# Attention over 2304 pixels: six more key blocks of the third query block are turned by VectorE and carried over device memory

## The chip, the cores and the metric

One core of one Trainium2 chip runs the whole program. The metric is the device time of one execution in microseconds. Below, TensorE is PE in the profile, VectorE is DVE, ScalarE is ACT, GpSimd is POOL, SyncE is SP; PEld is TensorE's weight load.

## What is computed

A non-local block over 8 images of 256 channels and 48 x 48 = 2304 pixels, float32:

```python
x_theta = conv1x1(x, w1, b1)          # 256 -> 128 channels
x_phi = conv1x1(x, w2, b2)
x_g = conv1x1(x, w3, b3)
x_g = x_g.reshape(B, -1, C_MID)       # (2304, 128) by reshape, not transpose
x_theta = x_theta.reshape(B, -1, C_MID)
x_phi = x_phi.reshape(B, C_MID, -1)
att = jnp.einsum('bnc,bcm->bnm', x_theta, x_phi)
att = jax.nn.softmax(att, axis=-1)
y = jnp.einsum('bnm,bmc->bnc', att, x_g)
y = y.reshape(B, C_MID, H, W)
x_last = conv1x1(y, w4, b4)
return x + x_last
```

## The kernel before

**Precision.** Most products are made from two float32r halves: a value is rounded to `_hi`, the remainder goes to `_lo`, and `three` issues hi x hi, hi x lo, lo x hi (L486, L487, L488). So each tile of probabilities needs a rounding copy (ScalarE) and a subtraction that makes the remainder (VectorE or GpSimd).

**Steps and blocks.** The 2304 queries of an image are 18 blocks of 128. A step handles GROUP = 3 query blocks against all 18 key blocks; there are 6 steps an image, 48 in all. Every step is an unrolled loop `for t in range(BLOCKS)` of 18 blocks t on each engine, and each engine executes its instructions in program order. In step s the engines do these together:

- the *scores of step s+1*: two units of 384 columns at each of t = 0 to 5, one at t = 6 to 11; VectorE copies two units (768 columns) from PSUM to `prob` and takes the maximum (L829); TensorE may be two such copies ahead;
- the *exponentials of step s+1* in thirds (`PARTS`) of a row of 2304 (L686), query block 0 at t = 3, 4, 5, block 1 at 6, 7, 8, block 2 at 13, 14, 15;
- the *weighing of step s*: `weigh(key)` at t = key + LAG with LAG = 4, the last four keys in the next step.

**Turning the probabilities.** Weighing needs them with keys on partitions. Query blocks 0 and 1 (`MOVED` = 2) are turned in 32x32 squares by VectorE (`turn_span`, L862, one third at each of t = 4 to 9) and the squares are moved to their partitions by DMAs from SP and ScalarE's queue (L303, L312, L316, L712). Query block 2 is turned in two ways. Its key blocks 0 to 11 are transposed by TensorE against `ident` into PSUM (`ps_t`, L612), in pairs at even t. Its key blocks 12 to 17 (the last third, `LATE_PART` = 2) are turned in squares by VectorE (`turn_late`, L871) at t = 16, written as a whole to the device memory tensor `p_rows` (`send_late`, L325), and read back in the next step in four DMAs (`fetch_late`, L332) that put the squares in place.

**Pairs.** Key blocks 2k and 2k+1 are pair k. At t = 2k ScalarE rounds query block 2's pair (L759 from PSUM for k < LATE_PAIR = 6, L764 from SBUF from there on, with a wait on `late_back` at the first of those), at t = 2k+1 it rounds the moved blocks' pair (L768). At t = 2k+1 VectorE makes the remainder of query block 2's pair (L855 from PSUM, L852 from SBUF) and GpSimd that of the moved blocks (L463). TensorE weighs pair k from t = 2k + 4 on, and waits for both remainders.

**Projections of the next image.** One 384-pixel chunk of x in each of steps 0, 1, 3, 4, two in step 2, none in step 5 and none for the last image. They take t = 12 to 14 (and 15 to 17): theta (L494), phi, g. GpSimd rounds x (L421, L428) at t = 3 and 5 (and 7 and 9), and theta's remainder at t = 12. In step 4 phi is split at t = 8, 10, 12, 14, 16, 17 (VectorE L818, GpSimd L445). g goes over device memory too (`g_rows`): chunks are stored as they come (L343) and loaded in six parts (L354).

**SP's queue.** SP waits and issues in program order. In one step: chunks of x (L290), at s = 0 the parts 2 to 5 of g (part 0 and 1 have been issued in the step before), the fetch of `p_rows`, the moves for the next step (with a wait on the turns), the load of x for the residual (L295), the store of g, the send of `late`.

Of the kernel before, what the change touches and what calls it, by code (L numbers as in the profile page):

```python
# [27 lines left out]
P = 128  # L28
# [5 lines left out]
def nonlocal_block(nc, x, w1t, b1, w2t, b2, w3t, b3, w4t, b4, out):  # L34
# [39 lines left out]
    UNITS_AT = {t: [u for u in range(STEP_UNITS) if unit_tick[u] == t] for t in range(T_PROJ)}  # L74
    DUBS_AT = {t: [u // 2 for u in UNITS_AT[t] if u % 2] for t in range(T_PROJ)}
    EXP_FROM = (3, 6, 13)
    EXP_ORDER = ((0, 1, 2), (0, 1, 2), (2, 0, 1))
    EXP_AT = {EXP_FROM[q] + i: (q, EXP_ORDER[q][i]) for q in range(GROUP) for i in range(PARTS)}
    assert all(EXP_FROM[q] > unit_tick[UNITS * (q + 1) - 1] for q in range(GROUP))
    LATE_THETA = 3  # L80
# [10 lines left out]
    SPAN = BLOCKS // PARTS  # L91
    SPAN_COLS = SPAN * QUAD
    MOVED = 2
    LATE_PART = PARTS - 1
    LATE_BLOCK = LATE_PART * (BLOCKS // PARTS)
    LATE_PAIR = LATE_BLOCK // PAIR
    LATE_SPAN = 16
    TURN_AT = {4 + q * PARTS + k: (q, k) for q in range(MOVED) for k in range(PARTS)}
    ALONE = 2
    MOVES = (QUADS + ALONE) * QUADS  # L100
# [9 lines left out]
    with ExitStack() as ctx:  # L110
        def sb(name, shape, dt=F32):
            return ctx.enter_context(nc.sbuf_tensor(name, shape, dt))
# [6 lines left out]


        g_rows = nc.dram_tensor("g_rows", [P, BLOCKS, 2, MID], F32, kind="Internal").ap()
        p_rows = nc.dram_tensor("p_rows", [P, QUADS, SPAN, QUAD], F32, kind="Internal").ap()
        ident = sb("ident", [P, P])
        ones = sb("ones", [P, 1, MID])
        w1 = sb("w1", [P, KC, MID])
# [22 lines left out]
        row_sum = sb("row_sum", [P, GROUP])  # L148
        inv_sum = sb("inv_sum", [P, 2, GROUP])
        quads = sb("quads", [P, MOVED, QUADS, BLOCKS, QUAD])  # L150
        late = sb("late", [P, QUADS, SPAN, QUAD])
        pt_hi = sb("pt_hi", [P, RING, GROUP, QUADS, PAIR, QUAD], F32R)
        pt_lo = sb("pt_lo", [P, RING, GROUP, QUADS, PAIR, QUAD], F32R)
        y_t = sb("y_t", [P, COLS])
# [123 lines left out]
        def has_next(s, last):  # L278
            return not (last and s == STEPS - 1)
# [5 lines left out]
        def _(sp):  # L285
# [33 lines left out]

            def send_late(steps_before):  # L320

                sp.wait_ge(late_turned, steps_before + 1)
                if steps_before:
                    sp.wait_ge(late_back, 16 * QUADS * steps_before)
                sp.dma_start(p_rows, late[:, :, :, :]).then_inc(late_sent, 16)  # L325

            def fetch_late(steps_before, s):

                sp.wait_ge(late_sent, 16 * (steps_before + 1))
                run_cols = SPAN * QUAD  # L330
                for b in range(QUADS):
                    sp.dma_start(prob[b * QUAD:(b + 1) * QUAD, s % 2, MOVED, LATE_BLOCK * MID:].rearrange("p (r x) -> p r x", r=QUADS),  # L332
                                 bass.AP(p_rows.tensor, b * run_cols,
                                         [[QUADS * run_cols, QUAD], [QUAD * QUADS * run_cols, QUADS], [1, run_cols]])
                                 ).then_inc(late_back, 16)
# [45 lines left out]
            def step(n, s, first=False, last=False):  # L381
                row, next_row = IMAGE * n, IMAGE * (n + 1)
                for c, _t in proj_chunks(s, last):
                    load_chunk(n + 1, c, next_row)
                if s == 0 and not first:
                    for part in range(2, GPARTS):
                        load_g(n, part)
                fetch_late(STEPS * n + s, s)
                if has_next(s, last):
                    move_first(STEPS * n + s + 1, (s + 1) % STEPS)  # L390
                    if s == STEPS - 1:
                        load_g(n + 1, 0)
                    move_both(STEPS * n + s + 1, (s + 1) % STEPS)
                    if s == STEPS - 1:
                        load_g(n + 1, 1)
                load_res(n, s, row)
                for c, _t in proj_chunks(s, last):
                    store_g(n + 1, c)
                if has_next(s, last):
                    send_late(STEPS * n + s + 1)  # L400
# [391 lines left out]
        def _(dve):  # L792
# [70 lines left out]
                                    prob[:, s % 2, q, k * PART:(k + 1) * PART].rearrange("p (t b e) -> p t b e", t=SPAN, b=QUADS)  # L863
                                    ).then_inc(span_turned, 1)

            def turn_late(steps_before, s):

                dve.wait_ge(probs_ready, GROUP * PARTS * steps_before + MOVED * PARTS + 1)
                if steps_before:
                    dve.wait_ge(late_sent, 16 * steps_before)  # L870
                nc.vector.transpose(late[:, :, :, :].rearrange("p b t a -> p t b a"),  # L871
                                    prob[:, s % 2, MOVED, LATE_BLOCK * MID:].rearrange("p (t b e) -> p t b e", t=SPAN, b=QUADS)
                                    ).then_inc(late_turned, 1)

            def output(n, s, k, src):
# [40 lines left out]
            def step(n, s, first=False, last=False):  # L916
# [3 lines left out]
                for t in range(BLOCKS):  # L920
                    if t == 0:
                        for c, at in proj_chunks(s - 1, last):
                            if at + 3 == BLOCKS:
                                rest_of_g(n + 1, c)
                    if has_next(s, last):
                        if t == 0 and not first:
                            dve.wait_ge(lo0_ready, PAIRS * g_step)
                        for d in DUBS_AT.get(t, ()):
                            scores(STEP_DUBS * (g_step + 1), (s + 1) % STEPS, d)
                    if t == T_SUM:  # L930
                        dve.wait_ge(probs_ready, GROUP * PARTS * (g_step + 1))
                        if not first:
                            dve.wait_ge(inv_ready, g_step)
                        nc.vector.tensor_reduce(row_sum[:, :], part_sum[:, s % 2, :, :], AX.X, ALU.add
                                                ).then_inc(sums_ready, 1)
                        dve.wait_ge(sums_ready, g_step + 1)
                        nc.vector.reciprocal(inv_sum[:, s % 2, :], row_sum[:, :]).then_inc(inv_ready, 1)
                    if t % PAIR == 1:
                        rest_of_probs(g_step, s, t // PAIR)
                    if t in TURN_AT and has_next(s, last):  # L940
                        if t == min(TURN_AT):
                            dve.wait_ge(block_moved, 16 * MOVES * (g_step + 1))
                        turn_span(g_step + 1, s + 1, *TURN_AT[t])
                    if t == LATE_SPAN and has_next(s, last):
                        turn_late(g_step + 1, s + 1)
                    if t == 2 and first:
                        turn_late(0, 0)
                    if t == T_LO and not first:
                        rest_of_y(g_step, s - 1)
                    if t - 1 in T_OUT and not first:  # L950
                        output(pn, ps_, T_OUT.index(t - 1), ps_o)
                    for c, at in proj:
                        if t == at:
                            theta_chunk(n + 1, c)
                        if t == at + 3:
                            rest_of_g(n + 1, c)
                    if s == SPLIT_STEP and not last:
                        for c in PHI_AT.get(t, ()):
                            split_phi(n + 1, c)
# [24 lines left out]
```

## Time and profile before

| | before |
|---|---|
| median of 3 runs | 1307.36 us (1305.08 to 1310.01) |
| the profiled execution | 1306.0 us, its span 1304.2 us |
| mean granted TensorE clock | 0.995 of full speed |
| PE busy | 1246.4 us, 96% |
| PEld busy | 1201.6 us, 92% |
| DVE busy | 1094.6 us, 84% |
| ACT busy | 908.2 us, 70% |
| POOL busy | 806.1 us, 62% |
| DMA, share of 16 engines | SP's queue 57.0%, ScalarE's queue 10.0% |

Busy shares are means over 48 steps that differ: in the trace, step 0 of the fifth image starts at 683.5 us, the steps behind it at 709.8, 735.3, 764.3, 789.7, 816.4 and the next image at 840.6. What an engine waits for is read from the order within a step. Times "from the span's start" are in us.

### The profile page before, as it was taken

The numbers are of one execution on the slowest core, as the hardware profiler recorded it, in microseconds if no ns is written. First come the engines' busy times: TensorE is split into PE (matmuls) and PEld (weight loads), VectorE is DVE, ScalarE is ACT, GpSimd is POOL, SyncE is SP. The second block draws the span as 40 slices with busy tenths as digits, with TensorE's granted clock in tenths as the row PEclk, the third lists the DMA queues.
The fourth block names the chain that finished last, engine by engine and source line by source line (L and its number), as shares of the span: only waits on it lengthen the run. The fifth ranks groups of instructions, "written<-read, shape, count | busy, mean of one in ns | idle before, by whom it ended". The sixth has DMA issues, their size and how long they took to land.

```text
span 1304.2 us, 23089 instructions
## 1 busy us (share of the span) xinstructions
PE 1246.4 (96%) x7344; PEld 1201.6 (92%) x7344; DVE 1094.6 (84%) x2314; ACT 908.2 (70%) x2024; POOL 806.1 (62%) x616
## 2 busy tenths in 40 slices
PE   7799999999999999999999999999999999999996
PEld 7699999999989998999999999899998999998995
DVE  6788888878988899788888988889888888888894
ACT  4477667767767676777776767677676767677674
POOL 2267575676666766566666666567674775745454
PEclk9899999999999999999999999999999999999999
DMA  4657758766487755975569567586676776666755
GB/s 149 197 158 206 206 158 224 195 205 189 139 246 211 204 153 156 273 206 160 170 178 280 166 171 195 174 245 178 179 209 178 213 196 182 203 197 176 188 137 142
DMA packets 169238, 247.53 MB, mean 190 GB/s; under 512 B 26784, under 2 KB 107680, under 8 KB 169120
## 3 DMA queue, kind: packets, MB, share of 16 engines
q1 hardware_dynamic: 141536, 205.61, 57.0%
q10 hardware_dynamic: 27584, 40.46, 10.0%
q8 instruction: 61, 1.00, 0.3%
q14 instruction: 57, 0.47, 0.1%
HBM read 76.09 MB, written 56.62 MB: 102 GB/s over the span
## 4 chain that ended last, share of the span: by engine, by line
PE 56%; DVE 17%; SPq 8%; POOL 6%; DMA 5%; ACT 4%; issue 4%; ACTq 0%
PE ps_s L486 9%; PE ps_s L488 9%; PE ps_s L487 9%; DVE quads L862 8%; PE ps_y L486 7%; PE ps_y L488 6%; PE ps_y L487 6%; DVE prob L829 6%; SPq L312 4%; PE ps_s L494 4%; DMA xc<-x 4%; POOL pt_lo L463 3%; PE ps_t L612 2%; SPq L303 2%; ACT prob L686 2%
## 5 line engine op out<-in xcount | busy, mean ns | idle before, releaser
L463 POOL TENSOR_TENSOR pt_lo<-prob,pt_hi 128x512 fp32r<-128x512 f32 x432 | 558.9, 1297 | 326.4 <-ACT pt_hi L768 325.8
L829 DVE TENSOR_SCALAR_CACHE_REDUCE prob<-ps_s 128x768 f32<-128x768 f32 x432 | 406.5, 948 | 93.0 <-PE ps_s L488 54.1
L686 ACT ACTIVATE prob<-prob,neg_max 128x768 f32<-128x768 f32 x432 | 401.8, 930 | 37.2 <-DVE neg_max L835 34.6
L486 PE MATMUL ps_y<-pt_hi,g 128*128 128x384 f32 x864 | 326.3, 378 | 28.4 <-POOL pt_lo L463 13.8
L768 ACT ACTIVATE pt_hi<-prob 128x512 fp32r<-128x512 f32 x432 | 271.9, 629 | 115.4 <-DMA prob<-quads 90.8
L486 PE MATMUL ps_s<-phi_hi,th_hi 128*128 128x384 f32 x864 | 301.0, 348 | 13.0 <-DVE prob L829 11.7
L488 PE MATMUL ps_y<-pt_hi,g 128*128 128x384 f32 x864 | 295.2, 342 | 0.0
L487 PE MATMUL ps_y<-pt_lo,g 128*128 128x384 f32 x864 | 294.9, 341 | 0.0
L487 PE MATMUL ps_s<-phi_lo,th_hi 128*128 128x384 f32 x864 | 292.2, 338 | 0.0
L488 PE MATMUL ps_s<-phi_hi,th_lo 128*128 128x384 f32 x864 | 291.7, 338 | 0.0
L862 DVE STREAM_TRANSPOSE quads<-prob 128x768 f32<-128x768 f32 x288 | 268.8, 958 | 0.4 <-ACT prob L686 0.4
L486 PEld LDWEIGHTS ps_y<-pt_hi,g 128*128 128x128 f32 x864 | 162.8, 188 | 44.6 <-issue 22.7
L759 ACT ACTIVATE pt_hi<-ps_t 128x256 fp32r<-128x256 f32 x288 | 110.5, 384 | 123.6 <-PE ps_t L612 115.4
L486 PEld LDWEIGHTS ps_s<-phi_hi,th_hi 128*128 128x128 f32 x864 | 162.9, 189 | 23.4 <-DVE prob L829 11.8
L487 PEld LDWEIGHTS ps_y<-pt_lo,g 128*128 128x128 f32 x864 | 164.1, 190 | 0.0
L487 PEld LDWEIGHTS ps_s<-phi_lo,th_hi 128*128 128x128 f32 x864 | 163.3, 189 | 0.0
L488 PEld LDWEIGHTS ps_y<-pt_hi,g 128*128 128x128 f32 x864 | 162.7, 188 | 0.0
L488 PEld LDWEIGHTS ps_s<-phi_hi,th_lo 128*128 128x128 f32 x864 | 162.6, 188 | 0.0
L852 DVE TENSOR_TENSOR pt_lo<-prob,pt_hi 128x256 fp32r<-128x256 f32 x144 | 89.8, 624 | 47.3 <-ACT pt_hi L764 47.2
L855 DVE TENSOR_TENSOR pt_lo<-ps_t,pt_hi 128x256 fp32r<-128x256 f32 x288 | 120.4, 418 | 9.5 <-ACT pt_hi L759 9.5
L612 PE MATMUL ps_t<-ident,prob 128*128 128x128 f32 x576 | 109.7, 272 | 3.4 <-ACT prob L686 3.4
L436 POOL TENSOR_TENSOR th_lo<-th_sum,th_hi 128x384 fp32r<-128x384 f32 x48 | 51.9, 1080 | 93.2 <-DVE th_hi L804 93.2
(93 smaller groups left out, 1527.2 us busy)
## 6 DMA issues: line engine op xcount, KB each, us to landing
prob<-quads SPq DMA_DIRECT2D x384, 144.0 KB, 3.2
prob<-quads SPq DMA_DIRECT2D x480, 72.0 KB, 2.1
prob<-quads ACTq DMA_DIRECT2D x288, 72.0 KB, 3.2
xc<-x SPq DMA_DIRECT2D x48, 384.0 KB, 6.2
g_rows<-g_stage SPq DMA_DIRECT2D x48, 384.0 KB, 4.2
g<-g_rows SPq DMA_DIRECT2D x48, 384.0 KB, 7.5
p_rows<-late SPq DMA_DIRECT2D x48, 384.0 KB, 4.7
prob<-p_rows SPq DMA_DIRECT2D x192, 96.0 KB, 2.5
```

What stands on the lines that cost most here:

```text
L463: nc.gpsimd.tensor_tensor(ring_moved(pt_lo, k), moved_pair(s, k), ring_moved(pt_hi, k).bitcast(F32), ALU.subtract).then_inc(lo0_ready, 1)
L486: nc.tensor.matmul(dst, w_pair[0], x_pair[0], start=begin, stop=False)
L487: nc.tensor.matmul(dst, w_pair[0], x_pair[1], start=False, stop=False)
L488: return nc.tensor.matmul(dst, w_pair[1], x_pair[0], start=False, stop=end)
L612: last_mm = nc.tensor.transpose(ps_t[:, (LATE_PAIR * g_step + k) % TURNED, j * MID:(j + 1) * MID], prob[:, s % 2, MOVED, (t + j) * MID:(t ...
L686: nc.scalar.activation(prob[:, s % 2, q, cols], prob[:, s % 2, q, cols], ACT.Exp, bias=neg_max[:, s % 2, q:q + 1], accum_out=part_sum[:, s ...
L759: nc.scalar.activation(ring_turned(pt_hi, k), turned_pair(g_step, k), ACT.Copy).then_inc(hi_ready, 1)
L768: nc.scalar.activation(ring_moved(pt_hi, k), moved_pair(s, k), ACT.Copy).then_inc(hi0_ready, 1)
L829: nc.vector.tensor_scalar(prob[:, s % 2, q, part * 2 * UNIT:(part + 1) * 2 * UNIT].rearrange("p (u c) -> p u c", u=2), ps_s[:, at:at + 2, ...
L852: nc.vector.tensor_tensor(ring_late(pt_lo, k), late_pair(s, k), ring_late(pt_hi, k).bitcast(F32), ALU.subtract).then_inc(lo_ready, 1)
L855: nc.vector.tensor_tensor(ring_turned(pt_lo, k), turned_pair(steps_before, k), ring_turned(pt_hi, k).bitcast(F32), ALU.subtract).then_inc( ...
L862: nc.vector.transpose(quads[:, q, :, k * SPAN:(k + 1) * SPAN, :].rearrange("p b t a -> p t b a"), prob[:, s % 2, q, k * PART:(k + 1) * PAR ...
```

## The change

The third query block's key blocks 6 to 11 join blocks 12 to 17 on the way over VectorE and device memory; TensorE transposes blocks 0 to 5 only. `LATE_PART` goes from 2 to 1, so `LATE_PAIR` from 6 to 3. `late` and `p_rows` hold FAR = 12 blocks. The exponentials of that query block are made in the order third 1, 2, 0 in place of 2, 0, 1. `turn_late` runs twice a step, at t = 15 and t = 16, and `send_late` waits for both. `fetch_late` reads twice the bytes with the same four DMAs. At s = 0 it is issued behind parts 2 and 3 of g, with parts 4 and 5 behind it.

```diff
-    EXP_ORDER = ((0, 1, 2), (0, 1, 2), (2, 0, 1))
+    EXP_ORDER = ((0, 1, 2), (0, 1, 2), (1, 2, 0))
...
-    LATE_PART = PARTS - 1
+    LATE_PART = 1
     LATE_BLOCK = LATE_PART * (BLOCKS // PARTS)
     LATE_PAIR = LATE_BLOCK // PAIR
-    LATE_SPAN = 16
+    FAR = BLOCKS - LATE_BLOCK
+    LATE_SPAN = {15: 1, 16: 2}
...
-        p_rows = nc.dram_tensor("p_rows", [P, QUADS, SPAN, QUAD], F32, kind="Internal").ap()
+        p_rows = nc.dram_tensor("p_rows", [P, QUADS, FAR, QUAD], F32, kind="Internal").ap()
...
-        late = sb("late", [P, QUADS, SPAN, QUAD])
+        late = sb("late", [P, QUADS, FAR, QUAD])
...
-                sp.wait_ge(late_turned, steps_before + 1)
+                sp.wait_ge(late_turned, len(LATE_SPAN) * (steps_before + 1))
...
-                run_cols = SPAN * QUAD
+                run_cols = FAR * QUAD
...
                 if s == 0 and not first:
-                    for part in range(2, GPARTS):
+                    for part in range(2, 4):
                         load_g(n, part)
                 fetch_late(STEPS * n + s, s)
+                if s == 0 and not first:
+                    for part in range(4, GPARTS):
+                        load_g(n, part)
...
-            def turn_late(steps_before, s):
-
-                dve.wait_ge(probs_ready, GROUP * PARTS * steps_before + MOVED * PARTS + 1)
+            def turn_late(steps_before, s, part):
+
+                dve.wait_ge(probs_ready, GROUP * PARTS * steps_before + MOVED * PARTS + EXP_ORDER[MOVED].index(part) + 1)
                 if steps_before:
                     dve.wait_ge(late_sent, 16 * steps_before)
-                nc.vector.transpose(late[:, :, :, :].rearrange("p b t a -> p t b a"),
-                                    prob[:, s % 2, MOVED, LATE_BLOCK * MID:].rearrange("p (t b e) -> p t b e", t=SPAN, b=QUADS)
+                nc.vector.transpose(late[:, :, (part - LATE_PART) * SPAN:(part - LATE_PART + 1) * SPAN, :].rearrange("p b t a -> p t b a"),
+                                    prob[:, s % 2, MOVED, part * PART:(part + 1) * PART].rearrange("p (t b e) -> p t b e", t=SPAN, b=QUADS)
                                     ).then_inc(late_turned, 1)
...
-                    if t == LATE_SPAN and has_next(s, last):
-                        turn_late(g_step + 1, s + 1)
-                    if t == 2 and first:
-                        turn_late(0, 0)
+                    if t in LATE_SPAN and has_next(s, last):
+                        turn_late(g_step + 1, s + 1, LATE_SPAN[t])
+                    if t < 2 and first:
+                        turn_late(0, 0, 1 + t)
```

## Rows read from the trace of the kernel before

**Rows 1.** Waits in total: who waited for whom: us, times, longest us

```profile
DVE prob L829 <- POOL pt_lo L463: 38.7, 39, 1.5
PE ps_y L486 <- POOL pt_lo L463: 13.8, 14, 2.8
```

**Rows 2.** Timeline of TensorE in a step 0: start us, us, engine, line, operation

```profile
696.43 0.38 PE L612 MATMUL ps_t<-ident,prob 128*128 128x128 f32 x2
...
696.83 0.34 PE L487 MATMUL ps_y<-pt_lo,g 128*128 128x384 f32 x1
697.00 0.34 PE L488 MATMUL ps_y<-pt_hi,g 128*128 128x384 f32 x1
```

**Rows 3.** Groups of instructions: count | busy us, mean ns of one | idle us before, releasers

```profile
L852 DVE TENSOR_TENSOR pt_lo<-prob,pt_hi 128x256 fp32r<-128x256 f32 x144 | 89.8, 624 | 47.3 <-ACT pt_hi L764 47.2
L871 DVE STREAM_TRANSPOSE late<-prob 128x768 f32<-128x768 f32 x48 | 46.4, 968 | 0.0
```

**Rows 4.** Timelines of VectorE, GpSimd and TensorE in a step 1 (709.8 to 735.3)

```profile
722.71 0.42 DVE L855 TENSOR_TENSOR pt_lo<-ps_t,pt_hi 128x256 fp32r<-128x256 f32 x1
...
731.51 1.19 DVE L852 TENSOR_TENSOR pt_lo<-prob,pt_hi 128x256 fp32r<-128x256 f32 x1 [0.70 <-ACT pt_hi L764]
...
722.06 1.28 POOL L463 TENSOR_TENSOR pt_lo<-prob,pt_hi 128x512 fp32r<-128x512 f32 x1
724.51 1.29 POOL L463 TENSOR_TENSOR pt_lo<-prob,pt_hi 128x512 fp32r<-128x512 f32 x1 [1.17 <-ACT pt_hi L768]
...
731.12 1.30 POOL L463 TENSOR_TENSOR pt_lo<-prob,pt_hi 128x512 fp32r<-128x512 f32 x1
...
726.40 0.34 PE L486 MATMUL ps_y<-pt_hi,g 128*128 128x384 f32 x1
```

**Rows 5.** Busy us by stretch, PE to POOL; then clock, DMA share, GB/s

```profile
683.50:699.50 16.00, 15.65 (x93) 14.87 (x91) 13.83 (x30) 11.23 (x27) 10.29 (x9) 1.00 1.06 304
...
735.30:742.90 7.60, 7.60 (x47) 7.46 (x46) 5.75 (x15) 3.81 (x9) 4.24 (x4) 1.00 1.00 324
```

**Rows 6.** The fetch in a step 0: duration ns, first and last start; to landing

```profile
L332 SPq DMA_DIRECT2D prob<-p_rows x4: 320/428/432, 691.9 to 693.2; - x4
...
DMA to landing us min/median/max: 6.9/7.1/9.3
```

**Rows 7.** Timeline of ScalarE in the same step 0: pair 3 and pair 6

```profile
694.50 0.39 ACT L759 ACTIVATE pt_hi<-ps_t 128x256 fp32r<-128x256 f32 x1 [0.47 <-PE ps_t L612]
...
702.55 0.42 ACT L764 ACTIVATE pt_hi<-prob 128x256 fp32r<-128x256 f32 x1 [2.04 <-DMA prob<-p_rows]
```

**Rows 8.** Stretches of the first step, TensorE alone: us, busy (count), clock, DMA, GB/s

```profile
52.90:57.30 4.40, 0.00 (x0) 0.87 0.79 237
56.20:63.00 6.80, 5.61 (x18) 0.50 0.30 91
```

**Rows 9.** A step 2 (from 735.3): the fetch, and pair 3 on ScalarE

```profile
L332 SPq DMA_DIRECT2D prob<-p_rows x4: 331/432/433, 741.1 to 742.4; - x4
...
DMA to landing us min/median/max: 2.9/3.0/3.4
...
745.43 0.39 ACT L759 ACTIVATE pt_hi<-ps_t 128x256 fp32r<-128x256 f32 x1
```

**Rows 10.** A step 1 (from 709.8): the fetch, and pair 3 on ScalarE

```profile
L332 SPq DMA_DIRECT2D prob<-p_rows x4: 318/462/973, 714.6 to 715.9; - x4
...
DMA to landing us min/median/max: 2.4/2.6/2.9
...
719.98 0.39 ACT L759 ACTIVATE pt_hi<-ps_t 128x256 fp32r<-128x256 f32 x1
```

**Rows 11.** The last step (from 1276.7): the fetch, and pair 3 on ScalarE

```profile
L332 SPq DMA_DIRECT2D prob<-p_rows x4: 312/432/433, 1284.2 to 1285.5; - x4
...
DMA to landing us min/median/max: 2.2/2.3/2.4
...
1284.81 0.38 ACT L759 ACTIVATE pt_hi<-ps_t 128x256 fp32r<-128x256 f32 x1 [1.04 <-PE ps_t L612]
```

## The prediction

> **What bounds the kernel now.** I read the page's busy shares first: TensorE's matmuls cover 96% of the span (the table above), so one expects its work to be the price of a step. Then the waits. TensorE is held up for little: the longest entry for it is 13.8 us in 1304 [rows 1]. VectorE at the head of a step waits for GpSimd's last remainder of the step before, 39 times for about a microsecond [rows 1]; that is slack which added VectorE work late in a step can use. The timeline in one step of each kind then tells what each engine does in its program order. The 48 steps last 23 to 30 us, and in the middle of each (blocks 4 to 11 of 18) VectorE runs without a gap: copies of scores, six 32x32 turns, remainders. TensorE is barely behind it there. So TensorE is the bound over a whole step, but at block 12 VectorE and GpSimd are nearly as late as it is.
>
> **What is removed.** Six of twelve transposes in each step, those of pairs 3, 4 and 5 of the third query block. From the start of a pair of transposes to the second matmul behind it is 696.83 - 696.43 = 0.40 us, of which one matmul's pitch (697.00 - 696.83 = 0.17) would remain [rows 2]: 0.22 us a pair, 0.66 us a step, 32 us in 48 steps. That is the most that TensorE can give. (The 0.38 us that the row names for two is pipeline depth, not price.) All three pairs stand at blocks 6, 8 and 10, in the stretch where VectorE has no gap, so TensorE would arrive early at block 12 and wait for the remainder of pair 4. By the two engines' times there I expect at most 0.3 of the 0.66 us to count even if nothing else changed.
>
> **What is added on VectorE.** One more 128x768 turn a step, 968 ns [rows 3], at block 15: there VectorE has the microsecond of slack of [rows 1] behind it, so most of it is hidden. Its cover is thin: behind it stand the rounding remainder of g, the second turn, the remainder of pair 8 and the first score copy of the next step, for which TensorE's fifth score unit waits. Without the cover it would be 0.97 us a step. In the steps that also round phi it delays a VectorE cast that GpSimd waits for, ahead of pair 8; there I expect most of it to show.
>
> Three remainders a step change from PSUM input (0.42 us [rows 4]) to two SBUF inputs (624 ns on average [rows 3]): +0.2 us each on average. The mean is made of short and long ones. At 731.51 such an instruction took 1.19 us and ended at 732.70, 0.28 after the GpSimd remainder (731.12 + 1.30) during which it began [rows 4]. The Trainium skill ("SBUF — State Buffer", Who interferes with whom) has a rule for this: a VectorE instruction with two SBUF inputs and a GpSimd instruction that reads SBUF exclude each other for a whole instruction; by it every overlap costs the rest of the other's time, and at three overlaps a step, each like the one of 1.19 us, that would be 2.3 us, against 0.6 by the average. Pair 3's remainder now runs at 722.71, inside GpSimd's 722.06 + 1.28 [rows 4]: as an instruction with two SBUF inputs it would end at 723.34 + 0.28 = 723.62 instead of 723.13, so +0.5 us in the gapless stretch. Bounds: 0 (GpSimd comes second) and 0.8 (begins just behind it). I take 0.5, which already eats TensorE's 0.3.
>
> **What is moved: the trip over device memory.** Twice the bytes go (768 KB out, 768 KB back each step), and they are needed six blocks earlier: ScalarE reads them for pair 3 at block 6, no longer pair 6 at block 12. ScalarE executes in order; behind the waiting instruction stand the exponentials of the next step's second query block, the moved pairs' rounding (which GpSimd waits for), the rounding of y. From pair 3 on, ScalarE has no gap until pair 5, so a delay there is handed on whole: to GpSimd's remainder of pair 4 and to TensorE at block 12. The slack there is small: GpSimd's remainder of pair 4 ends at 724.51 + 1.29 = 725.80 and TensorE's matmul that reads it starts at 726.40 [rows 4], 0.6 us later, of which I count 0.5.
>
> Price of the bytes: at the head of a step the DMA engines are full (share 1.00 at 324 GB/s, 1.06 at 304 GB/s [rows 5]). 384 KB more at 324 GB/s is 1.2 us for the write and 1.2 for the read. The reads are four issues 0.43 us apart [rows 6], so part of the second is covered by issuing: I take +2.0 us for the landing, bounds 1.2 and 2.4. By the Trainium skill ("DMA: Bandwidth & Descriptors", Anatomy of one DMA, a fit made on transfers that GpSimd issues: 2.0 us fixed and 436 GB/s) it would be 0.9 each, +1.8 us as an estimate.
>
> - *Step 0 of an image* (683.5 to 709.7). The fetch is issued at 691.9 to 693.2 and the last lands at 693.2 + 9.3 = 702.5 [rows 6], since four loads of g and one of x stand ahead of it in SP's queue. Pair 3 is rounded at 694.50, pair 6 already waited 2.04 us for it at 702.55 [rows 7]. The new order takes two loads of g (2 x 1.3 us at 304 GB/s) from ahead of the fetch and adds 1.3 + 1.3 for its own bytes: it lands about where it did. So ScalarE waits some 7 us (8.0 here; by the median landing 692.7 + 7.1 = 699.8 it would be 5.3). Less 0.5 of slack: 6.5 us, in 6 steps, 39 us. In the last image, without the loads of x, I estimate 4.5 us.
> - *Clock.* In such a wait TensorE has nothing for about 5 us. In the first step it had nothing from 52.9 to 57.3, and the granted clock was 0.50 (1.2 GHz) from 56.2 to 63.0 [rows 8]. Its 5.6 us of work there cost about 2.4 us. Partly covered by VectorE's chain: 1.4 us in each of 6 steps, 8 us (bounds 0 and 2.4).
> - *Step 2 of an image*: fetch lands at 742.4 + 3.4 = 745.8 [rows 9], with two loads of x ahead; pair 3 is rounded at 745.43 [rows 9]. Adding 2.0: 2.4 us late. GpSimd, which has two chunks of x to round there, has next to no slack to give: 7 steps, 17 us.
> - *Steps 1, 3, 4*: in one of them the fetch lands at 715.9 + 2.9 = 718.8, pair 3 is rounded at 719.98 [rows 10]. With 2.0 added, 0.8 us late. This and the lock above overlap rather than add, the turn at the step's end adds a few tenths: 0.8 us, 21 steps, 17 us.
> - *Step 5 and the last image's steps 1 to 4*: mostly the lock, as pair 3 is due later: 0.5 us, 11 steps, 5.5 us.
> - *Last step*: no scores, so it runs fast. Fetch lands at 1285.5 + 2.4 = 1287.9, pair 3 is rounded at 1284.81 [rows 11]: 5 us late with the bytes, 4 us counted.
> - *First step*: TensorE stands still anyway while the pipeline fills [rows 8]: nothing.
>
> Sum: 39 + 4.5 + 8 + 17 + 17 + 5.5 + 4 = 95 us on the profiled execution's 1306.0 (span 1304.2 and 1.8 around it): 1401, say 1400. The median of the runs shown is 1307.4, so this execution stands for them.
>
> **Rivals.**
> *The early fetch comes in time, TensorE's saving arrives.* For it: the new order takes two loads from ahead of the fetch. It decides if the fetch of step 0 lands before 694.5, and those of the others before their pair 3. Against it: the write alone landed 8.4 us into that step already and only then can the fetch be issued. Saving 0.3 to 0.66 us in 46 steps: about 1285 us. Chance 0.07.
> *VectorE becomes the bound.* The transfers hide, but 0.97 for the turn and 0.2 to 0.5 for the remainders come on its gapless chain. For it: the chain at blocks 4 to 11, and GpSimd's remainders running across it. Against: the turn stands where slack is. At 0.5 to 1.0 us a step: about 1340 us. Chance 0.15. (The rule of "SBUF — State Buffer" in the Trainium skill speaks for this one; with its 2.3 us a step in place of 0.5 to 1.0 it would be about 1415 us.)
> *Only step 0 of an image is late.* The added bytes find free engines elsewhere: 39 + 4.5 + 8 + 4 = 55 us, 1360 us. Chance 0.2.
> *As summed*: 1400 us. Chance 0.55. The rest, 0.03, is no change: lateness and saving cancel.
>
> **Numbers.** Own range of the likeliest: low with +1.2 us of bytes and no clock loss (34 + 3.5 + 11 + 6 + 3 + 3 = 60, 1366), high with 2.4 us and all of the clock (about 130, 1435). The range takes in the case of step 0 alone and nearly all of VectorE's: 1340 to 1435. Faster by over 0.5% (what a measurement of this kernel can tell from no change) 0.07, within it 0.05, slower 0.88.
>
> **What would show it.** In the profile after: transposes x288 and TensorE's busy time 30 us or more lower; a wait of ScalarE's copy (L764) for the DMA prob<-p_rows of 70 to 90 us in all, where [rows 7] have one of 2; in step 0 of each image about 7 us of it, and a granted clock under 1.00 behind it; remainders at L852 with a mean above 600 ns, x288; the DMA queue's share of the 16 engines' time up by some 8 points (2.4 us of bytes in 27). I am wrong if L764 waits less than 20 us (then the landing times are what I misjudged), or if it waits but TensorE does not (then the slack behind ScalarE is larger than the half microsecond I gave it).

## The result, and the profile after

| | before | after |
|---|---|---|
| median, same chip | 1306.22 us (4 runs) | **1423.61 us** (4 runs, 1417.99 to 1424.46) |
| span of the profiled execution | 1304.2 us | 1422.7 us |
| mean granted TensorE clock | 0.995 | 0.969 |

The ratio is **1.088, 95% interval 1.086 to 1.090**: 117 us slower. The forecast was 1400, its range 1340 to 1435.

The busy shares come first: TensorE's has fallen from 96% to 88% and no other engine's has risen, so the time went into waits. SP's DMA queue went from 57.0% to 63.4% of the 16 engines' time.

```profile
PE 1255.1 (88%) x7056; PEld 1198.6 (84%) x7056; DVE 1156.1 (81%) x2362; ACT 907.8 (64%) x2024; POOL 818.6 (58%) x616
...
q1 hardware_dynamic: 141536, 243.36, 63.4%
...
p_rows<-late SPq DMA_DIRECT2D x48, 768.0 KB, 5.7
prob<-p_rows SPq DMA_DIRECT2D x192, 192.0 KB, 4.2
```

(The last two rows are from the page's part on DMA issues: KB each, median us to landing. Before they were 4.7 and 2.5 us.) The waits in total, and the groups of the operations that changed. The first answers to the wait in [rows 7] (3.6 us in all before), the second and fourth to [rows 1]; the third was 38.5 us before. The groups answer to [rows 2, 3]:

```profile
ACT pt_hi L768 <- DMA prob<-p_rows: 129.2, 43, 9.0
PE ps_y L490 <- POOL pt_lo L467: 82.3, 64, 2.8
POOL x_hi L425 <- DMA xc<-x: 48.5, 28, 4.8
DVE prob L833 <- POOL pt_lo L467: 36.1, 38, 1.2
PE ps_y L490 <- issue: 29.6, 8, 5.0
PE ps_y L490 <- DVE pt_lo L856: 21.1, 23, 1.3
```

```profile
L856 DVE TENSOR_TENSOR pt_lo<-prob,pt_hi 128x256 fp32r<-128x256 f32 x288 | 162.0, 566 | 79.1 <-ACT pt_hi L768 76.2
L875 DVE STREAM_TRANSPOSE late<-prob 128x768 f32<-128x768 f32 x96 | 91.3, 960 | 0.0
L616 PE MATMUL ps_t<-ident,prob 128*128 128x128 f32 x288 | 54.9, 272 | 2.9 <-ACT prob L690 2.9
```

ScalarE's rounding of pair 3 (now L768) waits for the fetch in 43 of 48 steps, 3.0 us each on average. What TensorE waits for is mostly GpSimd (82.3 us; 13.8 before), one link further down: ScalarE rounds the moved blocks' pair late, so GpSimd's remainder of pair 3 or 4 is late. The 29.6 us put down to "issue" (the view names no releaser) are of the same kind: seven of the eight are the long holes in the steps 0, and in each of the eight a remainder of GpSimd's had ended 0.10 us before TensorE went on.

**A step 0** (742.3 to 776.2), the step of the same place as [rows 2, 6, 7] show. The fetch, then ScalarE, GpSimd and TensorE:

```profile
L333 SPq DMA_DIRECT2D prob<-p_rows x4: 320/429/432, 751.5 to 752.8; - x4
...
DMA to landing us min/median/max: 4.5/5.6/7.7
```

```profile
760.59 0.42 ACT L768 ACTIVATE pt_hi<-prob 128x256 fp32r<-128x256 f32 x1 [8.31 <-DMA prob<-p_rows]
...
753.16 1.83 POOL L425 TENSOR_TENSOR x_hi<-xc,ones 128x768 fp32r<-128x768 f32 x1 [4.65 <-DMA xc<-x]
754.95 1.26 POOL L467 TENSOR_TENSOR pt_lo<-prob,pt_hi 128x512 fp32r<-128x512 f32 x1
...
762.52 1.27 POOL L467 TENSOR_TENSOR pt_lo<-prob,pt_hi 128x512 fp32r<-128x512 f32 x1 [4.53 <-ACT pt_hi L772]
...
756.36 0.41 PE L490 MATMUL ps_y<-pt_hi,g 128*128 128x384 f32 x1 [2.06 <-POOL pt_lo L467]
...
763.90 0.66 PE L490 MATMUL ps_y<-pt_hi,g 128*128 128x384 f32 x1 [3.96 <-issue]
```

The last read lands at 752.8 + 7.7 = 760.5, 18.2 us into the step (19.0 in [rows 6]): where it did, as forecast. Pair 3 is now due there, and ScalarE stands still for 8.31 us. TensorE has two holes, not one. The second, 3.96 us (3.0 to 5.0 us in the steps 0), is the forecast one: GpSimd's remainder ends at 762.52 + 1.27 = 763.79. The first, 2.06 us, comes 7 us ahead of it and was not forecast: GpSimd waits 4.65 us for the next image's chunk of x, and its remainder of pair 2 stands behind that in its order. In the kernel before, the same two instructions stand thus:

```profile
693.04 1.84 POOL L421 TENSOR_TENSOR x_hi<-xc,ones 128x768 fp32r<-128x768 f32 x1 [1.44 <-DMA xc<-x]
694.84 1.30 POOL L463 TENSOR_TENSOR pt_lo<-prob,pt_hi 128x512 fp32r<-128x512 f32 x1
```

The chunk of x is issued ahead of the fetch and 0.5 us behind the doubled `send_late`: it takes 8.2 us to land where it took 5.8 (means over the six steps 0: 8.2 and 6.2).

**Steps 2, 3 and the last**: the fetch and ScalarE's pair 3, answering to [rows 9, 11] (step 3 is of the kind of [rows 10]):

```profile
L333 SPq DMA_DIRECT2D prob<-p_rows x4: 332/432/433, 809.7 to 811.1; - x4
...
DMA to landing us min/median/max: 3.8/4.4/6.2
```

```profile
L333 SPq DMA_DIRECT2D prob<-p_rows x4: 319/432/433, 842.7 to 844.0; - x4
...
DMA to landing us min/median/max: 2.9/4.0/4.8
```

```profile
817.35 0.42 ACT L768 ACTIVATE pt_hi<-prob 128x256 fp32r<-128x256 f32 x1 [3.02 <-DMA prob<-p_rows]
...
848.87 0.42 ACT L768 ACTIVATE pt_hi<-prob 128x256 fp32r<-128x256 f32 x1 [2.70 <-DMA prob<-p_rows]
```

```profile
L333 SPq DMA_DIRECT2D prob<-p_rows x4: 313/432/432, 1397.6 to 1398.9; - x4
...
DMA to landing us min/median/max: 2.9/3.7/4.4
```

Over all steps of a kind, the last landing, counted from the step's first transpose, moved (us, means, before to after): step 0 18.6 to 18.3, step 1 8.8 to 11.5, step 2 10.9 to 12.9, step 3 9.1 to 12.3, step 4 9.3 to 11.4, step 5 8.0 to 11.1.

**The clock.** Stretches at half clock, and their sum over all 17 of them in the trace (the columns as in [rows 5]):

```profile
467.67:474.50 6.83, 5.98 (x24) 5.50 (x23) 4.71 (x13) 3.67 (x10) 5.23 (x4) 0.50 0.50 124
...
757.80:768.04 10.24, 6.28 (x21) 5.59 (x20) 6.05 (x12) 6.83 (x17) 4.26 (x4) 0.50 0.66 139
...
sum 90.03, PE 72.11 PEld 67.73 DVE 54.55 ACT 52.63 POOL 46.97; mean PE 4.24 PEld 3.98 DVE 3.21 ACT 3.10 POOL 2.76
```

Before there were two such stretches, 14.4 us with 7.9 us of TensorE's work. The one at 757.8 (0.50, so 1.2 GHz) begins after the hole of 2.06 us, while TensorE works, and ahead of the one of 3.96. The one at 467.7 lies in a step 2: TensorE had just stood 2.32 us for GpSimd's remainder, up to 466.63. Of the 17, seven begin in the six steps 0, with 34.1 of the 72.1 us of TensorE's work: four inside the long hole, three ahead of it. The others lie in steps 2, 3 and 5, in the last image's step 0, and in the first and the last step.

**By kind of step**, from first transpose to first transpose, means in us; the last column is what the sum of the prediction had:

| step | before | after | difference x steps | predicted |
|---|---|---|---|---|
| 0 of an image | 27.06 | 34.14 | 7.08 x 6 = 42.5 | 39 + 8 (clock) |
| 0 of the last image | 23.87 | 28.54 | 4.7 | 4.5 |
| 2 | 29.26 | 32.15 | 2.89 x 7 = 20.2 | 17 |
| 1, 3, 4 | 25.62, 25.49, 26.66 | 26.97, 27.84, 27.51 | (1.35 + 2.35 + 0.85) x 7 = 31.9 | 17 |
| 5; last image's 1 to 4 | 24.30; 23.55 | 25.76; 24.66 | 1.46 x 7 + 1.11 x 4 = 14.7 | 5.5 |
| last; first | 27.48; 29.40 | 31.90; 29.91 | 4.4 + 0.5 | 4 + 0 |
| sum | | | 118.9 | 95 |

### The profile page after: what moved, and what is told of

It reads as the page before. It is cut to its first block, busy times and chain, and to the rows that moved or that the text cites. A ratio compares the mean times of both kernels' runs of the same rounds, so it can differ in the third digit from the quotient of the medians.

```text
span 1422.7 us, 22608 instructions
## 1 busy us (share of the span) xinstructions
PE 1255.1 (88%) x7056; PEld 1198.6 (84%) x7056; DVE 1156.1 (81%) x2362; ACT 907.8 (64%) x2024; POOL 818.6 (58%) x616
## 3 DMA queue, kind: packets, MB, share of 16 engines
q1 hardware_dynamic: 141536, 243.36, 63.4%
## 4 chain that ended last, share of the span: by engine, by line
PE 27%; DMA 24%; SPq 15%; DVE 13%; POOL 8%; ACT 7%; issue 7%; DVEq 0%; ACTq 0%; POOLq 0%
DMA p_rows<-late 11%; DMA prob<-p_rows 10%; SPq L313 7%; DVE quads L866 5%; POOL pt_lo L467 4%; PE ps_s L490 4%; PE ps_s L498 4%; PE ps_s L492 4%; PE ps_s L491 4%; PE ps_y L490 4%; ACT prob L690 3%; DVE prob L833 3%; PE ps_y L492 3%; PE ps_y L491 3%; DMA xc<-x 3%
## 5 line engine op out<-in xcount | busy, mean ns | idle before, releaser
L467 POOL TENSOR_TENSOR pt_lo<-prob,pt_hi 128x512 fp32r<-128x512 f32 x432 | 570.1, 1322 | 430.5 <-ACT pt_hi L772 429.0
L490 PE MATMUL ps_y<-pt_hi,g 128*128 128x384 f32 x864 | 327.5, 379 | 140.2 <-POOL pt_lo L467 82.3
L490 PEld LDWEIGHTS ps_y<-pt_hi,g 128*128 128x128 f32 x864 | 167.7, 194 | 178.0 <-issue 142.8
L492 PE MATMUL ps_y<-pt_hi,g 128*128 128x384 f32 x864 | 302.3, 350 | 0.0
L491 PE MATMUL ps_y<-pt_lo,g 128*128 128x384 f32 x864 | 302.0, 350 | 0.0
L866 DVE STREAM_TRANSPOSE quads<-prob 128x768 f32<-128x768 f32 x288 | 273.1, 964 | 26.2 <-ACT prob L690 26.0
L856 DVE TENSOR_TENSOR pt_lo<-prob,pt_hi 128x256 fp32r<-128x256 f32 x288 | 162.0, 566 | 79.1 <-ACT pt_hi L768 76.2
L768 ACT ACTIVATE pt_hi<-prob 128x256 fp32r<-128x256 f32 x288 | 117.9, 409 | 137.0 <-DMA prob<-p_rows 129.2
L491 PEld LDWEIGHTS ps_y<-pt_lo,g 128*128 128x128 f32 x864 | 169.3, 196 | 0.0
L492 PEld LDWEIGHTS ps_y<-pt_hi,g 128*128 128x128 f32 x864 | 168.3, 195 | 0.0
L763 ACT ACTIVATE pt_hi<-ps_t 128x256 fp32r<-128x256 f32 x144 | 55.1, 383 | 129.4 <-PE ps_t L616 127.1
L425 POOL TENSOR_TENSOR x_hi<-xc,ones 128x768 fp32r<-128x768 f32 x42 | 77.6, 1849 | 48.5 <-DMA xc<-x 48.5
```

The source lines that it names most:

```text
L425: nc.gpsimd.tensor_tensor(x_hi[:, c % HS, :, :].rearrange("p k (q m) -> p (k q) m", m=MID), xc[:, c % XS, :, :].rearrange("p k (q m) -> p ...
L467: nc.gpsimd.tensor_tensor(ring_moved(pt_lo, k), moved_pair(s, k), ring_moved(pt_hi, k).bitcast(F32), ALU.subtract).then_inc(lo0_ready, 1)
L490: nc.tensor.matmul(dst, w_pair[0], x_pair[0], start=begin, stop=False)
L491: nc.tensor.matmul(dst, w_pair[0], x_pair[1], start=False, stop=False)
L492: return nc.tensor.matmul(dst, w_pair[1], x_pair[0], start=False, stop=end)
L768: nc.scalar.activation(ring_late(pt_hi, k), late_pair(s, k), ACT.Copy).then_inc(hi_ready, 1)
```

## The experiments

All differences below are to the kernel before, run on the same chip between them. Experiments 1 to 4, 5 to 8, and 9 and 10 share a chip and a set of runs of the kernel before (median 1311.7, 1308.1 and 1309.8 us); across these sets only the differences are compared. Two costs had to be told apart: the trip (its bytes and its earlier deadline), and VectorE's remainders with two SBUF inputs (the exclusion with GpSimd). The first kernels take the trip away.

**1. No trip for blocks 6 to 11.** Pairs 3 to 5 of the third query block are read in place, unturned; blocks 12 to 17 travel as before. VectorE has the new remainders, but one turn.

```diff
+    TRIP, HERE = 2, 1
...
+            if k // 3 == HERE:
+                return prob[:, s % 2, MOVED, PAIR * k * MID:PAIR * (k + 1) * MID].rearrange("p (r x) -> p r x", r=QUADS)
...
-    LATE_SPAN = {15: 1, 16: 2}
+    LATE_SPAN = {16: 2}
```

> Left out: key blocks 6 to 11 of the third query block are neither turned nor carried; pairs 3 to 5 read them where the exponentials left them, so their weights are not turned. TensorE has the transposes of blocks 0 to 5 only, the trip is as before (384 KB, needed at pair 6), one turn a step. Late landing (my theory): nothing is left to wait for, so TensorE's saving shows as far as VectorE lets it: 1285 to 1310 us. VectorE as the bound through its two-SBUF-input remainders (rival): they are all still here, so 1330 us or more. Bytes on the DMA engines (rival): as before, 1285 to 1310 us.

Measured 1351.3 us, ratio 1.030 (1.028 to 1.033): +40, the rival's case and not the 1285 to 1310 expected. The late landing is not all there is. In this kernel's step 3 at 792.9, VectorE and then GpSimd:

```profile
805.75 0.93 DVE L861 TENSOR_TENSOR pt_lo<-prob,pt_hi 128x256 fp32r<-128x256 f32 x1
...
809.21 1.30 DVE L861 TENSOR_TENSOR pt_lo<-prob,pt_hi 128x256 fp32r<-128x256 f32 x1
...
805.10 1.30 POOL L470 TENSOR_TENSOR pt_lo<-prob,pt_hi 128x512 fp32r<-128x512 f32 x1
...
808.96 1.26 POOL L470 TENSOR_TENSOR pt_lo<-prob,pt_hi 128x512 fp32r<-128x512 f32 x1 [0.29 <-ACT pt_hi L777]
```

805.10 + 1.30 = 806.40, and VectorE ends at 806.68; 808.96 + 1.26 = 810.22, and it ends at 810.51. Each of these two, begun inside a GpSimd remainder, ends 0.28 to 0.29 us behind it, as in [rows 4]. In the whole trace 184 of the 288 remainders with two SBUF inputs begin inside a GpSimd instruction, and 183 of them end 0.28 to 0.32 us behind it; the other 104 take 0.42 us on average and 0.43 at most. Over the run:

```profile
L861 DVE TENSOR_TENSOR pt_lo<-prob,pt_hi 128x256 fp32r<-128x256 f32 x288 | 207.2, 723 | 33.6 <-ACT pt_hi L773 33.2
...
PE ps_y L493 <- DVE pt_lo L861: 54.0, 50, 1.6
```

TensorE now waits for VectorE's remainder itself, 54.0 us; before it was 11.7.

**2. The same with both turns.**

```diff
-    LATE_SPAN = {16: 2}
+    LATE_SPAN = {15: 1, 16: 2}
```

> As the run before, with the second turn (blocks 6 to 11, 128x768) made by VectorE each step and not carried; pairs 3 to 5 read unturned data. Late landing: the turn costs a few tenths of a microsecond a step, 5 to 20 us over the run before. VectorE as the bound: 0.97 us a step, 45 us over the run before.

Measured 1349.5 us, 1.029 (1.027 to 1.031): +38, so the second turn costs nothing that can be seen.

**3. Half the bytes, at the early deadline.** Blocks 6 to 11 make the trip, blocks 12 to 17 are read in place.

```diff
-    TRIP, HERE = 2, 1
+    TRIP, HERE = 1, 2
```

> Two turns, but only blocks 6 to 11 are carried (384 KB out and back) and are needed at pair 3, as in the changed kernel; blocks 12 to 17 are read unturned where they are. Late landing: the deadline without the added bytes. The landing comes 2 to 3 us sooner, so the waits of steps 1, 3, 4, 5 go and those of steps 0 and 2 stay in part: 1345 to 1375 us. If the earlier deadline were the whole cause: 1400 us or more. If the bytes were the whole cause: as the run without a trip.

Measured 1380.5 us, 1.052 (1.049 to 1.055), above what was expected: +69, 31 above the kernel of experiment 2. Step 0 takes 31.46 us (27.62 there), the last image's 26.86 (24.41), the other steps change little; 33.3 of ScalarE's 42.6 us lie in the six steps 0:

```profile
ACT pt_hi L773 <- DMA prob<-p_rows: 42.6, 15, 6.8
```

So with half the bytes, nearly only step 0 is late.

**4. All the bytes, at the old deadline.** The kernel of experiment 1 writes its turned third twice, and fetches the second copy to a spare tile. Pairs 6 to 8 wait for both. The bytes go in two writes and eight reads, where the changed kernel has one and four.

```diff
+                for h in range(2):
+                    sp.dma_start(p_rows[h], late[:, :, :, :]).then_inc(late_sent, 16)
```

> One turn; its 384 KB are written twice and read back twice (768 KB each way, eight reads in place of four, the second set to a place that nobody reads), needed only at pair 6; pairs 3 to 5 read unturned data. Late landing: bytes without the early deadline. Steps other than 0 have 4 us of room, so they cost nothing; step 0 lands at about pair 6 and may lose 1 to 4 us: 1300 to 1330 us. If the bytes themselves cost (rival: moves of the other query blocks delayed): 1370 us or more.

Measured 1359.3 us, 1.036 (1.034 to 1.039): +48, 8 above experiment 1. The expectation had counted from a kernel without the exclusion, so its 1300 to 1330 missed by that. Of the bytes alone it had step 0 lose 1 to 4 us, and it loses 1.0 (28.51 against 27.47); step 2, which was to lose nothing, loses 1.0 too (30.44 against 29.48).

**5. The remainders of pairs 3 to 5 from PSUM, no trip.** As experiment 1, but VectorE's remainder of these pairs reads a PSUM tile as its first input (the values are those of another pair). TensorE's first transposes of the next step wait for the last of these remainders, as they write the same tile.

```diff
+                if LATE_PAIR <= k < 2 * LATE_PAIR:
+                    nc.vector.tensor_tensor(ring_turned(pt_lo, k), turned_pair(steps_before, k), ring_turned(pt_hi, k).bitcast(F32),
+                                            ALU.subtract).then_inc(lo_ready, 1)
+                    return
```

> The run with no trip and one turn (1351 us), but the remainders of pairs 3 to 5 take what was last transposed in PSUM as their first input in place of the probabilities in SBUF, so their values are not those of their blocks. Mutual exclusion of VectorE's two-SBUF-input instruction and GpSimd's (my theory for what is left of the loss without a trip): the remainders fall from 723 ns on average to about 0.42 us for pairs 3 to 5, TensorE's 54 us of waiting for them goes, and the time falls to 1285 to 1315 us. If it is the order of the exponentials, the loads of g, or the six transposes gone that lengthens the middle of a step (rival): 1335 us or more.

Measured 1305.97 us in 10 runs, 0.998 (0.997 to 1.000): 2 us under the kernel before (1308.14), not to be told from none. The wait of 54.0 us is down to 13.4, about the 11.7 of before:

```profile
L865 DVE TENSOR_TENSOR pt_lo<-prob,pt_hi 128x256 fp32r<-128x256 f32 x144 | 93.2, 647 | 38.1 <-ACT pt_hi L773 38.1
...
PE ps_y L493 <- DVE pt_lo L861: 13.4, 40, 0.6
```

Two things follow. All of experiment 1's loss comes with the exclusion, as the new order of the exponentials and of the loads of g is in this kernel too: 40 + 2 = 42 us for 144 remainders. Up to 14 us of that is clock: at half clock TensorE worked 36.0 us in experiment 1, 7.8 here and 7.9 in the kernel before. And the 288 transposes removed give nothing that can be measured, though VectorE had no instruction more to execute here.

**6. Two trips.** The complete computation; each third is written and fetched by itself, and pair 3 waits for the first alone. The first is written ahead of the load of x for the residual and fetched ahead of every load of g, the second is fetched behind parts 2 and 3; the cut shows the writes.

```diff
+                if has_next(s, last):
+                    send_late(STEPS * n + s + 1, 0)
                 load_res(n, s, row)
                 for c, _t in proj_chunks(s, last):
                     store_g(n + 1, c)
                 if has_next(s, last):
-                    send_late(STEPS * n + s + 1)
+                    send_late(STEPS * n + s + 1, 1)
```

> The changed kernel with the trip in two halves: blocks 6 to 11 are sent first, ahead of the load of x for the residual, and fetched first, ahead of every load of g; blocks 12 to 17 follow with semaphores of their own, needed at pair 6. All that the reference needs is computed. Late landing: pair 3's data come 2 to 4 us sooner and the time falls to that of the runs without a trip, 1345 to 1365 us. If the bytes rather than the deadline cost: 1390 us or more.

Measured 1372.3 us, 1.049 (1.045 to 1.053), from three executions (a fourth took 6674 us, which no trace explains, and is left out): +64, slower than the 1345 to 1365 expected, 53 less than the changed kernel's +117. ScalarE still waits 46.5 us for the fetches.

**7. The fetch ahead of all loads of g.** The changed kernel with one edit.

```diff
-                if s == 0 and not first:
-                    for part in range(2, 4):
-                        load_g(n, part)
                 fetch_late(STEPS * n + s, s)
                 if s == 0 and not first:
-                    for part in range(4, GPARTS):
+                    for part in range(2, GPARTS):
                         load_g(n, part)
```

> The changed kernel with one edit: at step 0 of an image the fetch is issued ahead of parts 2 to 5 of g rather than behind parts 2 and 3. Late landing: step 0's fetch lands 2.5 us sooner, seven steps, 12 to 20 us off: 1403 to 1412 us. If parts 2 and 3 of g then come too late for pair 3's weighing (rival): no gain, 1420 us or more.

Measured 1399.2 us, 1.071 (1.067 to 1.074): +91, 26 less than the changed kernel. Step 0 goes from 34.14 to 30.63 us, and step 0 of the last image from 28.54 to 26.77; the mean landing in step 0 comes at 15.4 us instead of 18.3. The two loads of g were worth more than the 12 to 20 us expected.

**8. Two trips, and VectorE's turn ahead of the remainder of pair 3** at block 7. The complete computation.

```diff
-                    if t % PAIR == 1:
+                    if t % PAIR == 1 and t != 7:
                         rest_of_probs(g_step, s, t // PAIR)
                     if t in TURN_AT and has_next(s, last):
                         turn_span(g_step + 1, s + 1, *TURN_AT[t])
+                    if t == 7:
+                        rest_of_probs(g_step, s, t // PAIR)
```

> The kernel with two trips, and at block 7 VectorE makes its turn before the remainder of pair 3 instead of behind it, so that the remainder starts as GpSimd's own ends. All that the reference needs is computed. Exclusion: pair 3's wait of half a microsecond goes and with it the shift that runs pair 4's remainder into GpSimd's next one: 30 to 45 us under the run with two trips, 1305 to 1325 us. If the order inside the gapless stretch does not matter: as the run with two trips.

Measured 1362.2 us, 1.042 (1.038 to 1.046): the best complete kernel with the added trip, 10 us under experiment 6 (the intervals touch), still 54 above the kernel before and far from the 1305 to 1325 expected. Step 3 fell from 26.63 to 25.48 us and the last image's step 0 from 26.74 to 23.89, both the old value, and step 1 from 27.22 to 26.32; the others kept their loss. No complete kernel here beats the one before.

**9. The changed kernel, whole trip, with experiment 5's edit.** (It writes pairs 3 to 5's remainders from another pair's values.)

```diff
+                if LATE_PAIR <= k < 2 * LATE_PAIR:
+                    nc.vector.tensor_tensor(ring_turned(pt_lo, k), turned_pair(steps_before, k), ring_turned(pt_hi, k).bitcast(F32),
+                                            ALU.subtract).then_inc(lo_ready, 1)
+                    return
```

> The changed kernel with its trip, bytes and deadline whole, but VectorE's remainders of pairs 3 to 5 read a PSUM tile in place of prob, so no instruction of two SBUF inputs stands at blocks 7 to 11 (the remainder's values are wrong). It tells whether the costs of exclusion and of the late landing add or overlap. If they add, the 45 us that the exclusion cost without the trip come back whole: about 1378 us. If a landing that is late also draws the two engines' remainders apart, so that most of the exclusion is hidden by the wait in the steps that wait, I expect 15 to 30 us back: 1393 to 1408 us. Rival: the wait of ScalarE sets everything and the exclusion is free behind it: 1415 to 1423 us.

Measured 1411.6 us, 1.078 (1.075 to 1.081): +102. The time lies between the second case and the third; as a difference it is 15 us back, the low edge of the second. The first, that the costs add, falls. So the trip alone costs 102 us, and the exclusion that costs 42 without the trip adds about 15 with it. Not every step gains: step 0 takes 35.15 us here against 34.14 in the changed kernel, the last step 33.64 against 31.90.

```profile
ACT pt_hi L768 <- DMA prob<-p_rows: 131.2, 43, 9.8
PE ps_y L490 <- POOL pt_lo L467: 79.6, 69, 4.3
...
PE ps_y L490 <- DVE pt_lo L856: 6.1, 16, 0.6
```

**10. Experiment 8's order without the trip** (the kernel of experiment 1 with that edit, blocks 6 to 11 read in place).

> Kernel of the first experiment (blocks 6 to 11 of the third query block read in place, neither turned nor carried) with VectorE's turn ahead of the remainder of pair 3 at block 7. In the kernel of two trips this order gave 12 us. If it gives this by taking pair 3's remainder out from behind GpSimd's, it does so here too: 1336 to 1343 us against 1351. Rival: the 12 us came from the trip (the remainder stands later, when the transfer has landed), and here the order gives nothing: 1349 to 1353 us.

Measured 1335.0 us, 1.020 (1.017 to 1.023): +25, 14 less than experiment 1, as the first case had it. The order works without the trip, by the remainders themselves: 140 of the 288 begin inside a GpSimd instruction, 184 in experiment 1.

```profile
L861 DVE TENSOR_TENSOR pt_lo<-prob,pt_hi 128x256 fp32r<-128x256 f32 x288 | 183.4, 640 | 34.9 <-ACT pt_hi L773 34.5
```

It isn't free: steps 1 and 3 go from 26.7 and 26.9 to 25.5 and 25.4 us, step 2 from 29.5 to 30.8.

**How the 117 us are made up**, as differences to the kernel before: exclusion alone +40; with early deadline on half the bytes +69; with all bytes at the old deadline +48; with both, the changed kernel, +117. The last is 117 - 40 - 29 - 8 = 40 us more than its parts. By kind of step, the changed kernel's trace is 49.2 us longer than experiment 3's: 17.8 in the steps 0, 16.7 in step 2, 6.9 in step 3 and 8.9 in the last image's steps 1 to 4, the last step, step 5 and the first together, while steps 1 and 4 are 0.9 shorter. The landings say why. ScalarE comes to pair 3 at 9.9 to 10.2 us of a step (11.2 in step 5). With half the bytes the fetch lands at 15.6 us in step 0, 10.6 in step 2, and 8.4 to 9.3 in steps 1, 3 and 4, ahead of pair 3; with all of them at 18.3, 12.9, and 11.4 to 12.3, behind it. Neither the bytes nor the deadline is late in steps 1, 3 and 4 by itself. In steps 1 and 4 the wait for the landing stands in place of the exclusion, not on top of it: both together cost 1.35 and 0.85 us, the trip without the exclusion (experiment 9) 0.64 each.

## Why the prediction came out so

**Right in place and main cause.** The late landing is the main cost (experiment 9: 102 of 117), step 0 the largest part of it. Step 0 with its clock was 47 us in the sum and measured 42.5, in part by luck, as 1.1 us a step of it are waits behind the chunk of x, which was not in the sum; the last image's 4.5 measured 4.7; step 2's 17 measured 20; the last step's 4 measured 4.4. TensorE's saving, for which the sum has no term, is nothing that can be measured (experiment 5). The second turn costs nothing (experiment 2).

**The bytes, mis-sized.** The term was +2.0 us for the landing, bounds 1.2 and 2.4. Measured: the write 4.7 to 5.7 us, the read 2.5 to 4.2, together +2.7, and by kind of step +2.0 to +3.2 (steps 1 to 5). The working divided added bytes by the stretch's rate and took off part of the second for the issues, and the fetch came later than that. Other transfers (residual, g, the chunk of x, stores of the output) are on the same engines then; that they are the reason is likely, but no run here takes them away. By the Trainium skill ("DMA: Bandwidth & Descriptors", Anatomy of one DMA) the estimate had been +1.8 us, further off. This is the larger part of why the 17 us of steps 1, 3 and 4 measured 31.9: without the exclusion (experiment 9) they still cost (0.64 + 2.21 + 0.64) x 7 = 24.4 us, most of it in step 3, 27.70 us against 25.49.

**The exclusion, mis-sized, and hidden again.** It stood at 0.5 us a step. By itself it is 42 / 48 = 0.9 us a step, clock included. In step 5, where ScalarE waits for the fetch in three of seven steps only, the step is 1.46 us longer (25.76 against 24.30), and without the exclusion 0.15 (24.45, experiment 9). The working looked at pair 3 alone; the rows of experiment 1 show a pair ending late by 0.5 and another by 0.9 in one step. By the Trainium skill ("SBUF — State Buffer", Who interferes with whom) a VectorE instruction with two SBUF inputs contends with a GpSimd instruction that reads SBUF. The rows agree. The 2.3 us a step by which it was priced took three long overlaps in every step; in experiment 1 the added three take (207.2 - 93.2) / 144 = 0.79 us each against 0.42 from PSUM, together 1.1 us more. In the changed kernel the late landing pulls the two engines' remainders apart: at 817.80 and 849.32 VectorE's remainder takes 0.42 and 0.43 us, the mean over 288 is 566 ns against 723 in experiment 1, and 126 of them begin inside a GpSimd instruction against 184. That is why only about 15 of its 42 us show.

**The last image's steps 1 to 4** stood under the exclusion with 0.5 us, as pair 3 was said to be due later there. It is not: ScalarE comes to it at 9.95 us. Experiment 1 has these steps 0.13 us above before, experiment 9 0.87: it is the landing there too, at 12.0 us.

**Not in the working at all:** the chunk of x. In step 0 its landing moved by 0.7 us on average (10.3 to 11.0 from the step's start), GpSimd's remainder of pair 2 with it, and TensorE's waits for probabilities in the first 15 us of the step went from 0.7 to 1.8 us. The prediction asked who waits for the fetch, and not what else moves. That the doubled write holds the chunk up on the shared engines is not shown: in experiment 4, where the same bytes go in two writes just ahead of it, the chunk takes 6.7 us against 6.4 in experiment 1.

**The clock.** 8 us were counted, in step 0 alone. By [rows 8] 5.6 us of work at half clock cost 2.8 us rather than the 2.4 that it took. At half clock TensorE worked 72.1 - 7.9 = 64 us more than before, so at most 32 us were lost by it, if nothing else had set those stretches, and at most 34.1 / 2 = 17 of them in the six steps 0. No run here changes the clock alone, so its share within the waits stays open.

**The signs.** Transposes x288, L856 x288 (its mean 566, not over 600), a granted clock of 0.50 around the hole: seen, though three of the seven stretches in the steps 0 begin ahead of the long hole and not behind it. ScalarE's wait was to be 70 to 90 us and is 129.2, for the landings above. The queue's share rose 6.4 points of a longer span (8 forecast). TensorE's busy time was to fall by 30 us and rose by 8.7: its transposes went from 109.7 to 54.9 us, but at half clock a matmul starts every 0.32 us instead of 0.17, and that is counted as busy.

**The rivals.** The early fetch in time (1285) fell. VectorE as the bound (1340) has its mechanism: experiment 2 is that case, at 1349.5. Only step 0 late (1360) is what experiment 3 adds to it, 31 us (55 forecast, with the full bytes). The changed kernel has all three, and not as a sum.

## What to carry to other kernels

A deadline moved forward and bytes added can each be cheap and together dear: ask for every kind of step whether the new landing time passes the new deadline, with the landing taken, where a trace has them, from transfers of the new size at an equally busy time. When a queue gets more bytes, look at the landing of every transfer near it, not only of those behind it. Before an operand moves from PSUM to SBUF on VectorE, lay its start against GpSimd's instructions in the timeline: here 144 such instructions cost 42 us, and changing the order of two instructions gave 14 of them back.

## What the runs showed of the hardware

- A VectorE subtraction with two SBUF inputs that begins inside a GpSimd instruction ends 0.28 to 0.32 us behind it in 183 of 184 cases: 0.42 us becomes 0.93 and 1.30 (experiment 1). With one input in PSUM the same work takes 418 ns on average beside the same GpSimd instructions (experiment 5).
- The granted clock was 0.50 from 757.8 and from 467.7 on, in both cases with TensorE at work again after a hole of 2.06 and 2.32 us; in the second stretch TensorE was busy 5.98 of 6.83 us. So half clock is also found where no long hole is. In the step 0 at 917.0 no such stretch followed a hole of 2.05 us.
- Doubling a write of 384 KB raised its median landing by 1.0 us, doubling four reads of 96 KB raised theirs by 1.7.
